# Attention sums with the probabilities stationary and V streamed, normalised between two projection evacuations

### What is the reference?

```python
def _combined_mask(T, window, dilation, n_global):       # window 128, dilation 1, n_global 1
    local = (cols <= rows) & (diff <= window * dilation) & (diff % dilation == 0)
    glob = (rows < g) | (cols < g)
    return local | glob

Q = split_heads(x @ Wq.T + bq)                           # 16 heads of 64
K = split_heads(x @ Wk.T + bk)
V = split_heads(x @ Wv.T + bv)
scores = jnp.einsum('bhqd,bhkd->bhqk', Q, K) * scale
scores = jnp.where(mask[None, None], scores, jnp.float32(-1000000000.0))
attn = jax.nn.softmax(scores, axis=-1)
out = jnp.einsum('bhqk,bhkd->bhqd', attn, V)
...
shared = jax.nn.silu(flat @ Sg) * (flat @ Su) @ Sd
return (routed + shared).reshape(Bc, Tc, D)              # routed: one of two experts per token

xn = _layernorm(x, axis=-1)
x = x + attention(xn) + feed_forward(xn)
```

### Which lines change?

V is stored with 66 columns per head (64 values, two of ones) and not 192 per pair. In the sums the roles of the operands are swapped: a block of 128 keys by 128 queries of probabilities is the stationary operand and V's 66 columns are streamed, so queries come out on partitions and the denominators as a column. VectorE takes a reciprocal of four columns and multiplies by it into `att` (bf16); two transposes on TensorE turn the result into the other half of the same bank, and ScalarE copies it to `aTh`. ScalarE's two Ln and one Exp for the reciprocals are gone. VectorE's normalisation of a step stands between the evacuations of the first and the second half of the step's projections. The hunks with the signals' names, one wait in `gate`, a scratch name of ScalarE, and the memsets of the ones and of `V0` are left out.

```diff
@@ -17,7 +17,7 @@
 NE = 2
 EPS = 1e-5
 NT = T // 128
-VR = 192 * NP
+VR = 132 * NP
 NPT = 4
 NX = 5
 NST = 16 * NP
@@ -165,12 +165,12 @@
         part(hTr, 12288 + 2048 * i, [D]) for i in range(2)]
     wvf = [part(a1, 8192 + 4096 * i, [1024], F32) for i in range(2)] + [part(e1, 4096 * i, [1024], F32) for i in range(2)]
     V = part(hTr, 16384, [NT, VR])
-    vones = part(hTr, 16384, [NT * VR // 2], F32).rearrange("p (k a b) -> p k a b", k=NT, a=3 * NP)
+    vones = part(hTr, 16384, [NT * VR // 2], F32).rearrange("p (k a) -> p k a", k=NT)
     Qp = [part(e0, 0, [T]), part(e1, 0, [T])]
     Kp = [part(e2, 4096 * i, [T]) for i in range(2)]
     wqk = [part(e2, 8192 + 4096 * i, [2, 8, 128]) for i in range(2)]
     E0 = [part(e3, 4096 * i, [T]) for i in range(2)]
-    V0 = part(e3, 8192, [NP, 2, 128])
+    V0 = part(e3, 8192, [NP, 132])
     ust = [part(e0, 0, [T], F32), part(e2, 8192, [T], F32)]
     wo = [part(e0, 0, [8, 512]), part(e1, 0, [8, 512])]
     wd = [part(e2, 0, [16, 512]), part(e3, 0, [16, 512])]
@@ -178,8 +178,9 @@
     bvb = part(gur, 0, [D], F32)
     identf = part(misc, 5120, [128], F32)
     pt = [part(misc, 1024 * i, [512]) for i in range(NPT)]
-    rec = [part(misc, 5120 + 1024 * i, [256], F32) for i in range(2)]
-    lnd = [part(misc, 9216 + 1024 * i, [256], F32) for i in range(2)]
+    rec = [part(misc, 9216 + 16 * i, [4], F32) for i in range(2)]
+    first_ln = part(misc, 9248, [1], F32)
+    att = [part(misc, 10240 + 512 * i, [256]) for i in range(2)]
     mask = part(misc, 7168, [2, 512])
     bob = part(misc, 0, [D], F32)
     xst = [part(misc, 4096 + 2048 * i, [512], F32) for i in range(2)]
@@ -306,7 +308,13 @@
         return t[:, :].rearrange("p (q c) -> p q c", q=2)
 
     def v_dst(nt, ih):
-        return V[:, nt, 768 * ih:768 * ih + 768].rearrange("p (a b) -> p a b", a=4)
+        return V[:, nt, 528 * ih:528 * ih + 528].rearrange("p (a b) -> p a b", a=8)[:, :, 0:64]
+
+    def natural(c):
+        return chunk_bank(c)[:, 0:264].rearrange("p (a b) -> p a b", a=4)
+
+    def turned(c):
+        return chunk_bank(c).bitcast(BF16)[:, 768:1024]
 
 
     def tensor_program(pe):
@@ -417,8 +425,11 @@
             it, s = divmod(G, 8)
             P = [pt[(2 * G + hh) % NPT] for hh in range(2)]
 
-            def stationary(kt, hh):
-                return V[:, kt, 192 * it + 64 * hh:192 * it + 64 * hh + 128]
+            def values(kt, hh):
+                return V[:, kt, 132 * it + 66 * hh:132 * it + 66 * hh + 66]
+
+            def sums(c, j, hh):
+                return chunk_bank(c)[:, 132 * j + 66 * hh:132 * j + 66 * hh + 66]
 
             if G == 0:
                 pe.wait_ge(rt_vec.sem, rt_vec.at("dhl"))
@@ -426,32 +437,41 @@
             if G == 8 * 4:
                 pe.wait_ge(fill_vec.sem, fill_vec.at("v", NT - 1))
             if s == 0 and G >= 3:
-                pe.wait_ge(nrm_vec.sem, nrm_vec.at(G - 3))
+                pe.wait_ge(att_act.sem, att_act.at(G - 3))
             pe.wait_ge(msk_vec.sem, msk_vec.at(2 * G))
             pe.wait_ge(msk_pool.sem, msk_pool.at(2 * G + 1))
             for hh in range(2):
-                pe.matmul(chunk_bank(G)[:, 256 * hh:256 * hh + 256], stationary(2 * s, hh), P[hh][:, 0:256],
+                pe.matmul(sums(G, 0, hh), P[hh][:, 0:128], values(2 * s, hh),
                           start=(s == 0 and hh == 0), stop=False, skip_group_check=True)
             for hh in range(2):
-                mm = pe.matmul(chunk_bank(G)[:, 256 * hh + 128:256 * hh + 256], stationary(2 * s + 1, hh),
-                               P[hh][:, 256:384], start=False, stop=(s == 0), skip_group_check=True)
+                pe.matmul(sums(G, 1, hh), P[hh][:, 128:256], values(2 * s, hh),
+                          start=False, stop=False, skip_group_check=True)
+            for hh in range(2):
+                mm = pe.matmul(sums(G, 1, hh), P[hh][:, 256:384], values(2 * s + 1, hh),
+                               start=False, stop=(s == 0), skip_group_check=True)
             if s >= 1:
                 if s == 1:
                     pe.wait_ge(v0_in[it // 4].sem, 32)
                     pe.wait_ge(fill_act.sem, fill_act.at("e", it, 0))
                 elif s % 2 == 0:
                     pe.wait_ge(fill_act.sem, fill_act.at("e", it, s // 2))
-                for hh in range(2):
-                    mm = pe.matmul(chunk_bank(G)[:, 256 * hh:256 * hh + 256], V0[:, it, hh, :],
-                                   E0[it % 2][:, 256 * s:256 * (s + 1)],
+                for j in range(2):
+                    mm = pe.matmul(chunk_bank(G)[:, 132 * j:132 * j + 132],
+                                   E0[it % 2][:, 256 * s + 128 * j:256 * s + 128 * j + 128], V0[:, it, :],
                                    start=False, stop=True, skip_group_check=True)
             mm.then_inc(pv_mm.sem, pv_mm.tick(G))
             if s < 7:
                 if G >= 2:
-                    pe.wait_ge(nrm_vec.sem, nrm_vec.at(G - 2))
+                    pe.wait_ge(att_act.sem, att_act.at(G - 2))
                 for hh in range(2):
-                    pe.matmul(chunk_bank(G + 1)[:, 256 * hh:256 * hh + 128], stationary(2 * s + 1, hh),
-                              P[hh][:, 384:512], start=(hh == 0), stop=False, skip_group_check=True)
+                    pe.matmul(sums(G + 1, 0, hh), P[hh][:, 384:512], values(2 * s + 1, hh),
+                              start=(hh == 0), stop=False, skip_group_check=True)
+
+        def turn(c):
+            pe.wait_ge(nrm_vec.sem, nrm_vec.at(c))
+            for j in range(2):
+                mm = pe.transpose(turned(c)[:, 128 * j:128 * j + 128], att[c % 2][:, 128 * j:128 * j + 128], ident[:])
+            mm.then_inc(att_mm.sem, att_mm.tick(c))
 
         transposes(0)
         transposes(1)
@@ -470,22 +490,24 @@
             scores(G)
             for key, i, last in STEPS[G][0]:
                 fill(key, i, last)
+            if G >= 2:
+                turn(G - 2)
             if G >= 1:
                 pv(G - 1)
             for key, i, last in STEPS[G][1]:
                 fill(key, i, last)
+        turn(NDS - 2)
         pv(NDS - 1)
 
         def row0_out():
             pe.wait_ge(fill_act.sem, fill_act.at("s", NP - 1))
-            pe.wait_ge(nrm_vec.sem, nrm_vec.at(8 * NP - 1))
-            pe.wait_ge(nrm_vec.sem, nrm_vec.at(8 * NP - 2))
+            pe.wait_ge(att_act.sem, att_act.at(NDS - 1))
             for half in range(2):
                 for kt in range(16):
                     for j in range(4):
                         it = 4 * half + j
-                        mm = pe.matmul(pb[7][32 * j:32 * j + 32, 192 * half:192 * half + 192], P0[:, kt, :],
-                                       V[:, kt, 192 * it:192 * it + 192], start=(kt == 0), stop=(kt == 15))
+                        mm = pe.matmul(pb[7][32 * j:32 * j + 32, 132 * half:132 * half + 132], P0[:, kt, :],
+                                       V[:, kt, 132 * it:132 * it + 132], start=(kt == 0), stop=(kt == 15))
             mm.then_inc(o0_mm.sem, o0_mm.tick("out"))
 
         def row0_transposes():
@@ -612,6 +634,8 @@
 
         for k in range(64):
             gate(k)
+            if k == 0:
+                turn(NDS - 1)
             if k >= 8:
                 up(k)
             if k == 7:
@@ -659,10 +683,8 @@
                                    op0=ALU.mult, op1=ALU.mult).then_inc(ln_vec.sem, ln_vec.tick("shift", nt))
 
         def v_evac(nt, ih, bank):
-            return v.tensor_tensor(v_dst(nt, ih).rearrange("p a (b c) -> p a b c", b=3)[:, :, 0:3:2, :],
-                                   bank.rearrange("p (a b c) -> p a b c", a=4, b=2),
-                                   bvb[:, 512 * ih:512 * (ih + 1)].rearrange("p (a b c) -> p a b c", a=4, b=2),
-                                   ALU.add)
+            return v.tensor_tensor(v_dst(nt, ih), bank.rearrange("p (a b) -> p a b", a=8),
+                                   bvb[:, 512 * ih:512 * (ih + 1)].rearrange("p (a b) -> p a b", a=8), ALU.add)
 
         def slots(key):
             v.wait_ge(fill_mm.sem, fill_mm.at(*key))
@@ -832,15 +854,14 @@
                 msk_vec.sem, msk_vec.tick(i))
 
         def normalize(c):
-            it, cc = divmod(c, 8)
-            bank = chunk_bank(c)
-            R = rec[c % 2]
-            v.wait_ge(den_act.sem, den_act.at("rec", c))
-            if c == 0:
-                v.wait_ge(xn_out[0].sem, 64)
-                v.wait_ge(xn_out[1].sem, 64)
-            v.tensor_mul(aTh[it // 4][0:64, it % 4, 256 * cc:256 * (cc + 1)], bank[0:64, 0:256], R[0:64, :])
-            v.tensor_mul(aTh[it // 4][64:128, it % 4, 256 * cc:256 * (cc + 1)], bank[64:128, 256:512], R[64:128, :]).then_inc(
+            v.wait_ge(pv_mm.sem, pv_mm.at(c))
+            v.reciprocal(rec[c % 2].rearrange("p (a b) -> p a b", a=4), natural(c)[:, :, 64:65]).then_inc(
+                nrm_vec.sem, nrm_vec.tick("rec", c))
+            if c >= 2:
+                v.wait_ge(att_mm.sem, att_mm.at(c - 2))
```

(50 more changed lines are left out.)

### What did one profiled run look like?

The page is one execution under the profiler, slowest core; times in us unless marked ns, Lnnn a source line. Parts: engine busy times, 40 slices in busy tenths (PEclk is TensorE's granted clock), DMA queues, the critical chain, the costliest instruction groups (busy, mean ns, idle before and its releaser), DMA issues.

```text
span 1060.3 us, 19358 instructions; the slowest of 8 cores (1050.0 to 1060.3 us)
## 1 busy us (share of the span) xinstructions
PE 1016.1 (96%) x6843; PEld 587.1 (55%) x6843; DVE 446.9 (42%) x859; ACT 408.1 (38%) x706; POOL 276.4 (26%) x292
## 2 busy tenths in 40 slices
PE   3999999899999999999999999999999999998994
PEld 1454454455554444444444544598999989843442
DVE  3756676578752122122111111355555555523431
ACT  4756666588841111111022110033233332644652
POOL 2133235554310000010143432112000000156661
PEclk9999999999999999999999999999999999999998
DMA  9692112233019842210243445236665534096441
GB/s 254 173 230 37 21 22 21 20 36 67 4 43 166 135 75 41 40 21 1 80 139 132 147 120 159 80 59 142 120 107 96 104 76 81 13 178 224 133 140 51
DMA packets 33964, 100.30 MB, mean 95 GB/s; under 512 B 7499, under 2 KB 7627, under 8 KB 31184
## 3 DMA queue, kind: packets, MB, share of 16 engines
q0 software_dynamic: 16384, 66.38, 31.9%
q1 hardware_dynamic: 17200, 32.15, 9.9%
q10 hardware_dynamic: 288, 0.52, 0.3%
HBM read 124.20 MB, written 21.53 MB: 137 GB/s over the span
## 4 chain that ended last, share of the span: by engine, by line
PE 88%; DMA 3%; ACT 2%; issue 2%; DVE 2%; another core or an unknown queue 1%; POOL 1%; ACTq 0%; SPq 0%; DVEq 0%; POOLq 0%
PE pb L588 11%; PE pb L578 11%; PE pb L511 10%; PE pb L547 10%; PE pb L357 10%; PE pb L522 9%; PE pb L610 6%; PE pb L544 5%; PE pb L363 3%; PE pb L331 2%; DMA out<-e,row 2%; PE pb L412 2%; DMA hT<-x 1%; PE pb L433 1%; PE pb L369 1%
## 5 line engine op out<-in xcount | busy, mean ns | idle before, releaser
L357 PE MATMUL pb<-xr,e 128*128 128x512 bf16 x512 | 130.6, 381 | 1.7 <-DVE e L705 1.7
L1097 ACT ACTIVATE hT<-pb 128x256 bf16<-128x256 f32 x135 | 50.2, 372 | 209.6 <-PE pb L578 209.6
L588 PE MATMUL pb<-xr,e 128*128 128x256 bf16 (+1 forms) x1008 | 127.8, 267 | 0.9 <-issue 0.9
L578 PE MATMUL pb<-xr,e 128*128 128x256 bf16 (+1 forms) x1008 | 127.7, 267 | 0.0
L511 PE MATMUL pb<-xr,gur 128*128 128x512 bf16 x512 | 119.8, 379 | 0.4 <-DVE e L740 0.4
L610 PE MATMUL pb<-xr,hT 128*128 128x512 bf16 x480 | 110.5, 383 | 5.6 <-ACT xr L1091 2.8
L547 PE MATMUL pb<-e,hT 128*128 128x512 bf16 x512 | 115.7, 379 | 0.0
L1146 POOL TENSOR_TENSOR misc<-misc 128x512 bf16<-128x512 bf16 x64 | 74.0, 1156 | 125.4 <-ACT misc L1044 122.6
L522 PE MATMUL pb<-xr,gur 128*128 128x512 bf16 x448 | 105.8, 379 | 0.0
L1065 ACT ACTIVATE hT<-pb 128x512 bf16<-128x512 f32 x64 | 38.1, 597 | 167.9 <-PE pb L511 167.9
L887 DVE TENSOR_TENSOR hT<-hT,pb 128x512 bf16<-128x512 bf16 x56 | 38.5, 687 | 151.2 <-PE pb L522 151.1
(11 more groups left out here) (168 smaller groups left out, 1280.6 us busy)
## 6 DMA issues: line engine op xcount, KB each, us to landing
e<-GUr POOLq DMA_DIRECT2D x16, 1024.0 KB, 9.9
gur<-GUs POOLq DMA_DIRECT2D x16, 512.0 KB, 7.6
misc<-x SPq DMA_DIRECT2D x32, 256.0 KB, 3.1
z<-misc SPq DMA_DIRECT2D x32, 256.0 KB, 2.0
hT<-x SPq DMA_DIRECT2D x10, 512.0 KB, 7.0
e<-Wqk POOLq DMA_DIRECT2D x8, 512.0 KB
e<-Ds POOLq DMA_DIRECT2D x2, 2048.0 KB, 21.9
e<-Dr POOLq DMA_DIRECT2D x8, 512.0 KB, 12.0
```

What stands on the lines that cost most here:

```text
L357: mm = pe.matmul(bank[:], wqk[it % 2][:, 0 if kind == "q" else 1, i, :], xnT[:, i, 512 * n:512 * (n + 1)], start=(i == 0), stop=(i == 7))
L578: mm = pe.matmul(pb[GB[n % 4]][:, 0:width], wts[:, 0, td, :], xs(td, cols.start, cols.stop), start=(td == 0), stop=(td == 7))
L588: mm = pe.matmul(pb[UB[n % 4]][:, 0:width], wts[:, 1, td, :], xs(td, cols.start, cols.stop), start=(td == 0), stop=(td == 7))
```

### How fast was the old version?

| | |
|---|---|
| Time before, median of 3 runs | 1063.18 us (1061.8 to 1064.39) |
| Profiled execution, its own time | 1062.19 us |
| Span of the profiled (slowest) core | 1060.3 us |
| Spans of the 8 cores | 1050.0 to 1060.3 us |
| TensorE (PE) busy | 1016.1 us, 96% |
| VectorE (DVE) busy | 446.9 us, 42% |
| ScalarE (ACT) busy | 408.1 us, 38% |
| GpSimd (POOL) busy | 276.4 us, 26% |
| Mean granted TensorE clock of that core | 0.990 |

### What did the forecast say?

TensorE was taken to bound the 64 attention steps: 11.8 us saved there and about 0.8 in row 0, less one to two us for losses at switches, gave a forecast of 1052 us, range 1047 to 1060.

### Did it help?

New time over old: 0.9896, so faster.

| | before | after |
|---|---|---|
| Median of 9 runs | 1064.39 us (1059.59 to 1071.4) | 1054.78 us (1048.11 to 1073.68) |
| Ratio of after to before | | 0.9896, 95% interval 0.9868 to 0.9923 |
| Spans of the 8 cores, profiled run | 1050.0 to 1060.3 us | 1038.0 to 1050.6 us |
| Median of these 8 spans | 1054.6 us | 1044.1 us |

The account below looks back on a forecast made before the run.

Parts of the forecast that it names:

- A 66-column matmul runs at its columns, not at its weight load: Attention sums: 66 columns at 0.42 ns each take 27.5 ns; two-column matmuls loading 128 by 128 take 26 ns.
- the sum of 11.8 us for the steps: All 64 attention steps: 28,256 columns fall away on TensorE, first and last steps of head pairs counted as they are.
- A light step's sums take four matmuls of 256 columns and four of 128: Step of eight projection matmuls, 2.71 us: sums take 0.64 us before, 0.45 with the change, 0.19 less.
- A transpose costs 56 ns: Two added 128-column transposes per light step on TensorE, 56 ns each, read from eight between 36.43 and 36.88 us.
- Row 0's 128 matmuls lose 0.8 us: Row 0's matmuls, 2.75 us from 313.36 to 316.11, were to lose about 0.8 us.
- One to two us for losses at switches: Allowance of one to two us taken off the forecast gain for losses at switches.
- ScalarE and VectorE get looser, off the path: Attention steps: ScalarE trades three operations for one copy, VectorE two multiplications for one of twice the rows and a reciprocal.
- Each transpose has a step's half and more between its inputs and its turn, so few waits: Attention steps: the distance from inputs to turn lets the transposes bring few new waits on TensorE.
- The way to slower that was named: Short matmuls run at 55 ns, saving nothing, and transposes wait: 6 us more, 1069 us; slower given 0.07.
- the transposes' wait for VectorE: Part of the way to slower: transposes wait about 0.1 us per step for VectorE.

### Why was the prediction right, and where its sizes were off?

The forecast was 1052 us from 1063.18, 0.9895 of before; measured was 0.9896, interval 0.9868 to 0.9923. The main cause is the one that was argued: TensorE bounds the 64 attention steps, and the swapped operands make it stream fewer columns. The sums with their transposes take 30.1 us of its time and not 40.2, which is 10.1 of the 11.0 us that the stretch from the first scores to row 0's sums lost (231.8 to 220.75). With four matmuls of 110 columns added to each step, 12.2 us of TensorE's time in all, the stretch was 232.8 us and the kernel took 1.0014 of before.

- "A 66-column matmul runs at its columns, not at its weight load": right, and mis-sized. Row 0's scores, two-column matmuls that each have a new 128 by 128 load, start 25 ns apart, so the load by itself does not hold a matmul of 66 columns. Those of 66 columns take 29 ns for a pair's first head and 33 to 35 for the second, 31.5 on average, where 28 was put in; over 496 of them that is 1.7 us. This is the largest term by which the sum of 11.8 us for the steps came out as 10.1. The sum put every matmul at 0.42 ns a column; the transposes and the 132-column matmuls took more than that too, and so did the sums before (109 and 56 ns for 256 and 128 columns), which nearly cancels. With V's heads stored 96 columns apart and not 66, three of the four second-head matmuls of a step also take 29 ns, so part of the excess, 0.5 us of the 1.7, hangs on where the streamed values start; the next matmul then took 5 ns longer, and no gain in time was shown.
- "A light step's sums take four matmuls of 256 columns and four of 128": true of a full step (0.66 us before, 0.48 now with the transposes, for 0.19 less forecast). The step whose length was quoted beside it, 2.71 us, has the last sums of a head pair and only two of 128; it lost 0.15 us. The total was counted with the right numbers, so nothing of the forecast hung on this.
- "A transpose costs 56 ns": 56 at the median, 59 on average with the few waits behind it, 7.5 us in all.
- "Row 0's 128 matmuls lose 0.8 us": right, 2.76 to 1.96 us.
- "One to two us for losses at switches": this allowance covered the mis-sized pace; no other loss was found. A gain of 0.8 us that was not forecast stands against it: one wait of TensorE for VectorE, behind its small router operations near 123 us, went from 1.70 to 0.93 us. It is VectorE's and not the columns': with the normalisation put back behind both evacuations it is 1.5 us. That the forecast of the total met the measured ratio so closely (0.9895 and 0.9896) is in part luck, since the allowance and this gain happened to balance the mis-sized pace, and the interval (0.9868 to 0.9923) would have held many other sums.
- "ScalarE and VectorE get looser, off the path": right that this is no source of the gain. The kernel before with ScalarE's three denominator operations left out kept its stretch at 231.0 us and 0.9985 of its time (0.9944 to 1.0025); and with TensorE's columns given back, as above, both engines are as light as in the new kernel and nothing is gained. Beyond the 0.8 us of that one wait no run shows that their relief gained anything over the kernel before.
- "Each transpose has a step's half and more between its inputs and its turn, so few waits": true of the kernel as changed (0.8 us idle ahead of the transposes on the slowest core), and much nearer to false than it was argued. The step and more between a transpose's inputs and its turn is not slack by itself; it is enough only because of two parts that the prediction treated as side matters, the place of VectorE's normalisation between the two evacuations of a step and the lighter ScalarE. With the normalisation put back behind both evacuations the stretch was 240.9 us and the kernel took 1.0098 of before (1.0047 to 1.0149). With ScalarE's old operations and one VectorE multiplication put back between sums and transposes it was 229.9 us; with ScalarE's operations alone put back beside the chain, 223.9.
- The way to slower that was named, 55 ns per short matmul, did not happen. The real one was the transposes' wait for VectorE, which was put at 0.1 us per step. When the normalisation stands in the other place the stretch grows by 20.2 us, 0.3 per step on average; 15.4 us of waiting then stand ahead of the transposes, in about 15 of the 64 steps.

The pace can be set against the Trainium skill, page "TensorE: Matmul & The Clock Gate". Its section "Wait — 56ns, not 53.3ns?" has a start-to-start floor of about 25 ns however few the columns; the 25 ns of the two-column matmuls here agree. Its section "Back-to-back issue gap" puts the isolated gap at the columns over 2.4 GHz plus 2.5 ns, which would be an estimate of 30 ns for 66 columns; the trace has 29 for the first head and more for the second, and 56 ns for 128 columns, where the same section's figure for sustained load-and-matmul pairs, about 81 ns, is not what this kernel shows.

### What carries over to other kernels?

In a stage that TensorE bounds, count its columns: an operand swap that streams the narrow side (66 columns) and holds the wide one pays even with a transpose added, as long as the streamed width takes longer than a load and its matmul can follow each other (25 ns here). A transpose that reads what another engine makes puts that engine's order of work on the path, so place the normalisation ahead of an evacuation whose own input comes late; here the place alone decided between 0.990 and 1.010 of before. An engine whose relief is worth nothing before such a change (0.8 us) can be what the change needs afterwards (3.2 us for ScalarE's old load alone, 9.2 with VectorE waiting for it and one more VectorE operation): test the load on the new kernel too.

### What did the runs show that was not expected?

- The second head's 66-column matmuls take 33 to 35 ns and the first head's 29, and storing V's heads at multiples of 192 bytes takes the excess away in three places of four, while the 132-column matmul behind them goes from 57 to 62 ns. Why the fourth keeps 35 ns stays open; the starts of what the matmuls write in PSUM were not varied.
- One evacuation's place in VectorE's queue moved a TensorE-bound stretch by 20.2 us, while 75 us of ScalarE's work taken off the kernel before moved it by 0.8.
- Single waits of 2 to 5 us between 197 and 212 us are on one core or another in several runs, the kernel before among them (3.15 us on core 3). They are why the stretch is told as a median; their cause was not looked for.
